# First layer's logits in four 32-row tiles, its PSUM banks shared anew, and each attention's first tile in two halves

## The edit

The first layer's logits use four row tiles of 32 rows (4 heads each), so that a product streams 256 columns instead of 512 and a tile has 8 products instead of 4; both halves of the heads are made at once, in four banks. Two of these banks are lent to the keys and values of the next layer's heads. AC, VW and the first layer's transposes and queries get other banks, so AC and VW no longer share one. The orders of all engines in the first layer's steps are rewritten for that. The norms of four tiles instead of two are taken as one batch ahead of the layer-1 attention, and those of tiles 2 and 3 for layer 2 are done during `pair1`. The first tile of either attention is worked on in two halves of 8 heads with banks of their own, the first half's logits, maximum, subtraction, exponential and division before the last heads' VW; the last step's `vw` and the last `wo0` come later.

```diff
-ROWS = 64
+ROWS = 32
...
-    return TILES + n - 2
...
-BATCHES = ((0, 2), (0, HALF), (HALF, HALF))
-BATCH_END = (2, 2 + HALF, 2 + 2 * HALF)
+    return TILES + n - HALF
...
+BATCHES = ((0, HALF), (0, HALF), (HALF, HALF))
+BATCH_END = (HALF, 2 * HALF, 3 * HALF)
...
-        pT0_ps = s_banks[:, 2, :]
-        q0_ps = [s_banks[:, 3, c * S:(c + 1) * S] for c in range(DC)]
-        vo0_ps = s_banks[:, 2, :]
+        pT0_ps = bank4[:, :]
+        q0_ps = [bank7[:, c * S:(c + 1) * S] for c in range(DC)]
+        vo0_ps = bank4[:, :]
...
-        kT_bank = [bank4[:, :], s_banks[:, 2, :]]
-        vT_bank = [bank5[:, :], s_banks[:, 3, :]]
+        kT_bank = [s_banks[:, 2, :], s_banks[:, 2, :], bank4[:, :]]
+        vT_bank = [s_banks[:, 3, :], s_banks[:, 3, :], bank5[:, :]]
         ac_bank = [[bank6[:, :], bank6[:, :]], [s_banks[:, 0, :], s_banks[:, 1, :]]]
-        vw_bank = [[bank6[:, :], bank6[:, :]], [bank5[:, :], bank7[:, :]]]
-        bqk_bank = [s_banks[:, 3, :], bank4[:, :]]
+        vw_bank = [[bank5[:, :], bank5[:, :]], [bank5[:, :], bank7[:, :]], [bank5[:, :], bank6[:, :]]]
+        first_sx_ps = [[s_banks[:, 0, :], s_banks[:, 1, :]], [bank6[:, :], s_banks[:, 3, :]]]
+        bqk_bank = [bank6[:, :], bank4[:, :]]
...
# ScalarE, a step of the first layer
                 pT0_copy(i, 1)
+                exp0(i, p, 1)
                 ac_copy(h1, bass.ds(h1, 1), w1)
...
                 vo0_copy(i)
-                vw_odd(h2, hp, w2)
                 bqk_copy(i, bass.ds(h1, 2))
+                if next_tile:
+                    exp0(i + 1, 1 - p, 0)
...
# VectorE, a step of the first layer
+                max0(i, p, 1)
                 if not next_tile:
-                    dve.wait_ge(x1_done, 2)
+                    dve.wait_ge(x1_done, HALF)
                     batch_moments(0)
-                if not (first and p == 0):
-                    out0(i - 1, 1 - p)
+                out0(i - 1, 1 - p)
+                sub0(i, p, 1)
                 if next_tile:
+                    bias_v_add(h1, w1, 0)
+                    bias_v_add(h2, w2, 0)
                     masked0(i + 1, 1 - p, 0)
...
                     residual0(i - 1)
-                if next_tile:
+                    vw_even(h1, hp, w1)
+                    masked0(i + 1, 1 - p, 1)
+                    moments0(i - 1)
                     max0(i + 1, 1 - p, 0)
+                    normal0(i - 1)
                     sub0(i + 1, 1 - p, 0)
+                    vw_even(h2, hp, w2)
                 else:
                     batch_normal(0)
...
+                    residual0(i - 1)
+                    moments0(i - 1)
                     normal0(i - 1)
...
+                    first_half(0)
+                    bias_v_add(h1, w1, 0)
+                    bias_v_add(h2, w2, 0)
+                    first_half_weights(0)
...
# TensorE
-            def s0(i, p, c):
-
-                if p == 0 and c == 0:
+            def s0(i, p):
+
+                if p == 0:
                     pe.wait_ge(q0_out, i + DC)
                     pe.wait_ge(kblk_done, i + DC)
-                if isinstance(i, int) and i == 0:
+                if some(i):
+                    pe.wait_ge(sc0_done, DC * i)
+                    pe.wait_ge(kT_out, 2 * i)
+                    pe.wait_ge(vT_out, 2 * i)
+                else:
                     pe.wait_ge(kT0_out, DC)
-                if some(DC * i + c):
-                    pe.wait_ge(sc0_done, DC * i + c)
-                for t in range(RT):
-                    rows_of = slice(t * ROWS, (t + 1) * ROWS)
-                    last = mm(s0_ps[:, t], qT0[rows_of, c, p * P:(p + 1) * P],
-                              kblk[rows_of, c].rearrange("p g t -> p (g t)"))
+                for c in range(DC):
+                    for t in range(RT):
+                        rows_of = slice(t * ROWS, (t + 1) * ROWS)
+                        last = mm(s0_ps[:, t, c * HT * S2:(c + 1) * HT * S2], qT0[rows_of, c, p * P:(p + 1) * P],
+                                  kblk[rows_of, c].rearrange("p g t -> p (g t)"), skip_group_check=True)
                 last.then_inc(s0_mm, 1)
...
+            def first_scores(layer, half):
+
+                n = layer * TILES
+                pe.wait_ge(hT_out, DC * n + DC)
+                pe.wait_ge(ac_out, layer * H + (half + 1) * HP)
+                if layer == 0:
+                    pe.wait_ge(sc0_done, DC * TILES)
+                elif half == 0:
+                    pe.wait_ge(x_done, n)
+                else:
+                    pe.wait_ge(vT_out, LAYERS * H)
+                for c in range(DC):
+                    last = mm(first_sx_ps[layer][half], hT[0][:, c],
+                              AC[:, c, 0, half * HP:(half + 1) * HP, :].rearrange("p h t -> p (h t)"), c, DC)
+                last.then_inc(s_mm if half else half_mm, 1)
+
+            def tile0(b, p, last=False):
...
+                keys(h1, w1)
+                keys(h2, w2)
+                if p:
+                    pe.wait_ge(q0_out, DC * (b + 1 if last else b + 2))
+                turn_back0(i - 1)
                 turn0(i, p, 0)
                 vals(h1, w1)
                 vals(h2, w2)
...
+                turn_o0(i - 1, 1 - p)
+                turn0(i, p, 1)
+                pe.wait_ge(bqk_out, i)
+                ac(h1, w1)
                 if next_tile:
-                    s0(i + 1, 1 - p, 0)
...
+                    s0(i + 1, 1 - p)
                     wo0(i - 1)
...
                 turn0(i, p, 2)
-                vw(h1, w1)
                 if next_tile:
-                    s0(i + 1, 1 - p, 1)
+                    vw(h1, w1)
+                ac(h2, w2)
+                if not next_tile:
+                    first_scores(0, 0)
                 turn0(i, p, 3)
-                ac(h2, w2)
+                if next_tile:
+                    vw(h2, w2)
...
# keys(), first layer: their bank is a logits bank
+                if layer == 0:
+                    pe.wait_ge(sc0_done, h - w % 2 + DC)
...
# attention(layer)
-                pe.wait_ge(ac_out, heads)
+                first_scores(layer, 1)
                 if layer == 0:
                     turn_back0(TILES - 1)
-                first_scores(layer)
-                if layer == 0:
-                    turn_o0(TILES - 1, 1)
-                    wo0(TILES - 1)
-                bias_row(layer)
+                for j in range(2):
+                    vw(heads - 2 + j, SLOTS - 2 + j, 1 if layer else 2)
+                pe.wait_ge(half_pm, 2 * layer + 1)
+                pe.wait_ge(bqk_out, (layer + 1) * HP)
+                half_turn(n0, 0)
                 pair(0, first=True)
```

More of the change, by code:

```diff
@@ L159, in build @@
         fc1 = sb("fc1", [P, DC, F])
+        first_xn = xn[0:2] + [over(f"first_xn{j}", [P, D], "fc1", j * D, F32) for j in range(2)]
         bfc1 = sb("bfc1", [P, FC])
@@ L466, in _ @@
                 x_plus_bias(n - 2, 0)
+            for n in range(TILES + 2, TILES + 4):
+                rstd_of(ln_of1(n), eps1[:])
             with pool.Fori(SLOTS + 1, LAYERS * SLOTS) as r:
@@ L572, in bqk_copy, with first_exp @@
                     .then_inc(bqk_out, 1)
+            def first_exp(layer):
+                act.wait_ge(half_sub, layer + 1)
+                nc.scalar.activation(px[:, 0:HP], px[:, 0:HP], ACT.Exp, scale=SCALE1).then_inc(half_exp, 1)
             def vw_odd(h, hp, w, layer=0):
@@ L618, in tile0 @@
                         hT_out_of(first_hT_ps[n], n, n, 0)
+                pT0_copy(i, 2)
+                if next_tile:
+                    vw_odd(h1, hp, w1)
+                else:
+                    ac_copy(h2, bass.ds(h2, 1), w2)
+                pT0_copy(i, 3)
+                if next_tile:
+                    ac_copy(h2, bass.ds(h2, 1), w2)
+                    vw_odd(h2, hp, w2)
+                else:
+                    first_exp(0)
+                if p == 0 and not last:
+                    q_out(b + 1)
                 vo0_copy(i)
-                vw_odd(h2, hp, w2)
                 bqk_copy(i, bass.ds(h1, 2))
+                if next_tile:
+                    exp0(i + 1, 1 - p, 0)
+                else:
+                    vw_odd(h1, hp, w1, 2)
+                    vw_odd(h2, hp, w2, 2)
             act.wait_ge(kv_cols_done, 2)
@@ L746, in _ @@
                     pair1(2 * r + k, 2 * r + k - HP, 2 * k)
-            for k in range(2):
-                pair1(LAYERS * HP - 2 + k, HP - 2 + k, 2 * k, last=k == 1)
+            pair1(LAYERS * HP - 2, HP - 2, 0)
+            first_exp(1)
+            pair1(LAYERS * HP - 1, HP - 1, 2, last=True)
             attention(1)
@@ L905, in vw_even, with divide, add_bqk, maximum @@
                                       vw_ps(layer, w)[0:S2]).then_inc(vw_even_out, 1)
-            def tile0(b, p, first=False, last=False):
+            def divide(h, done):
+                nc.vector.tensor_tensor(pm[:, h, :], px[:, h, 0:S2], rs[:, h].unsqueeze(2)
```

(134 more changed lines are left out.)

186 lines of the change are left out of this document (63 added, 123 removed).

## What the kernel has to compute

```python
# first layer, hidden_state = x, encoder_hidden_state = ctx_2048
q = hidden_state @ Wq + bq
k = encoder_hidden_state @ Wk + bk
v = encoder_hidden_state @ Wv + bv
q = q.reshape(b, l, KVH, GROUPS, HD).transpose(0, 2, 3, 1, 4)
k = k.reshape(b, s, KVH, HD).transpose(0, 2, 1, 3)
v = v.reshape(b, s, KVH, HD).transpose(0, 2, 1, 3)
scores = jnp.einsum('bkgld,bksd->bkgls', q, k) * scale
scores = scores + encoder_attention_mask[:, :, None, :, :]
attn = jax.nn.softmax(scores, axis=-1)
out = jnp.einsum('bkgls,bksd->bkgld', attn, v)
out = out.transpose(0, 3, 1, 2, 4).reshape(b, l, H)
x = out @ Wo + bo + hidden_state
# layer norm with gamma, beta
...
# twice: x = x + _cross_attention(_layer_norm(x), ctx_2048, ...)
qh = (q_in @ wq + bq).reshape(b, q_len, H, K)
kh = (kv_in @ wk + bk).reshape(b, t, H, K)
vh = (kv_in @ wv + bv).reshape(b, t, H, K)
kh = jnp.concatenate([kh, jnp.broadcast_to(bias_k, (b, 1, H, K))], axis=1)
vh = jnp.concatenate([vh, jnp.broadcast_to(bias_v, (b, 1, H, K))], axis=1)
logits = jnp.einsum('bqhk,bthk->bhqt', qh, kh) / scale
weights = jax.nn.softmax(logits, axis=-1)
ctx = jnp.einsum('bhqt,bthk->bqhk', weights, vh).reshape(b, q_len, H * K)
return ctx @ wo + bo
# then x + gelu(_layer_norm(x) @ w_fc1 + b_fc1) @ w_fc2 + b_fc2
```

## The kernel as it stood

| | before |
|---|---|
| median of 3 runs | 411.73 us (411.49 to 413.86) |
| profiled execution | 411.64 us, span 409.9 us |
| TensorE matmul, weight load busy | 385.1 us (94%), 292.1 us (71%) |
| VectorE, ScalarE, GpSimd busy | 274.3 (67%), 190.0 (46%), 97.0 us (24%) |
| mean granted TensorE clock | 0.988 |
| chain that ended last | TensorE 77%, VectorE 9%, ScalarE 5% |

### One profiled run, no edit

The page is one execution under the profiler, slowest core; times in us unless marked ns, Lnnn a source line. Parts: engine busy times, 40 slices in busy tenths (PEclk is TensorE's granted clock), DMA queues, the critical chain, the costliest instruction groups (busy, mean ns, idle before and its releaser), DMA issues.

```text
span 409.9 us, 6251 instructions
## 1 busy us (share of the span) xinstructions
PE 385.1 (94%) x2052; PEld 292.1 (71%) x2052; DVE 274.3 (67%) x428; ACT 190.0 (46%) x347; POOL 97.0 (24%) x162
## 2 busy tenths in 40 slices
PE   7999999999999898799999999999869899999997
PEld 6667667767676655566678888886536565689987
DVE  0685966968769468879994322325988989857361
ACT  1466666467556632322443556554434234556130
POOL 1030505325133404211111000000253322724100
PEclk8999999999999999899999999999989999999999
DMA  7922023032130220000000445370000000000101
GB/s 256 365 45 82 26 79 104 2 102 59 43 103 18 95 95 1 0 2 0 0 0 2 114 142 153 109 303 0 0 0 2 1 0 0 0 2 2 51 2 51
DMA packets 13061, 24.72 MB, mean 60 GB/s; under 512 B 5744, under 2 KB 7920, under 8 KB 12656
## 3 DMA queue, kind: packets, MB, share of 16 engines
q1 hardware_dynamic: 11952, 24.12, 18.1%
q10 hardware_dynamic: 1088, 0.31, 0.4%
HBM read 23.38 MB, written 1.05 MB: 60 GB/s over the span
## 4 chain that ended last, share of the span: by engine, by line
PE 77%; DVE 9%; ACT 5%; issue 4%; POOL 2%; DMA 2%; ACTq 0%; DVEq 0%; POOLq 0%
PE bank L1166 30%; PE s_banks L1166 27%; PE bank L1450 3%; PE s_banks L1231 3%; DMA hcols<-in_heads_dram 2%; PE s_banks L1171 2%; PE bank L1172 2%; PE bank L1173 2%; PE bank L1171 2%; PE s_banks L1173 2%; PE s_banks L1172 2%; DVE pxm L999 2%; DVE mx L983 1%; DVE sm L990 1%; DVE sx L979 1%
## 5 line engine op out<-in xcount | busy, mean ns | idle before, releaser
L1166 PE MATMUL bank<-VW,pT 128*128 128x256 f32 (+1 forms) x256 | 61.6, 394 | 2.8 <-ACT pT L668 2.2
L1166 PE MATMUL s_banks<-AC,hT 128*128 128x512 f32 (+1 forms) x128 | 57.6, 593 | 0.4 <-DVE sx L1015 0.4
L1166 PEld LDWEIGHTS bank<-VW,pT 128*128 128x128 f32 x256 | 48.9, 197 | 12.3 <-issue 3.2
L904 DVE COPY VW<-bank 64x512 f32 (+1 forms) x32 | 21.8, 682 | 44.5 <-PE bank L1166 44.3
L668 ACT COPY pT<-bank 128x512 f32<-128x512 f32 x32 | 17.6, 588 | 68.6 <-PE bank L1450 68.6
L1166 PEld LDWEIGHTS s_banks<-AC,hT 128*128 128x128 f32 x128 | 24.1, 190 | 24.4 <-issue 23.8
L366 POOL TENSOR_TENSOR ve<-mv,eps 128x1 f32<-128x1 f32 x22 | 4.2, 193 | 149.7 <-DVE mv L791 149.7
L1166 PE MATMUL bank<-ring,vT 128*128 128x256 f32 x128 | 34.3, 390 | 2.7 <-ACT AC L565 2.7
L1166 PE MATMUL s_banks<-ctxT,ring 128*128 128x256 f32 x128 | 32.5, 379 | 0.0
L840 DVE TENSOR_TENSOR scores_sb<-s_banks,mask 128x1024 f32<-128x1024 f32 x16 | 19.5, 1217 | 18.9 <-PE s_banks L1166 18.8
L1166 PE MATMUL bank<-ctxT,ring 128*128 128x256 f32 x128 | 30.5, 381 | 0.0
(11 more groups left out here) (144 smaller groups left out, 795.9 us busy)
## 6 DMA issues: line engine op xcount, KB each, us to landing
ring<-in_heads_dram SPq DMA_DIRECT2D x32, 512.0 KB, 3.5
fc<-in_fc_dram SPq DMA_DIRECT2D x2, 1024.0 KB, 6.1
X<-in_x_tok_dram SPq DMA_DIRECT2D x1, 1024.0 KB, 10.8
out_dram<-X SPq DMA_DIRECT2D x8, 128.0 KB, 1.9
xT<-in_xT_dram SPq DMA_DIRECT2D x1, 768.0 KB, 12.3
w<-in_w_dram SPq DMA_DIRECT2D x1, 640.0 KB, 5.5
rows<-in_rows_dram SPq DMA_DIRECT2D x4, 128.0 KB, 10.2
ctxT<-in_ctxT_dram SPq DMA_DIRECT2D x1, 256.0 KB, 2.8
```

The source lines that it names most:

```text
L904: nc.vector.tensor_copy(VW[rows_to, 0::2, hp, :].rearrange("p b a d -> p b (a d)"), vw_ps(layer, w)[0:S2]).then_inc(vw_even_out, 1)
L1166: return nc.tensor.matmul(out, lhsT, rhs, start=(k == 0), stop=(k == n - 1), **kw)
```

## On the chip

Faster: a run takes 5.3% less time than it did.

| | before | after |
|---|---|---|
| median | 411.91 us (411.49 to 413.86) | 390.07 us (389.9 to 390.16) |
| ratio | | 0.947 (95% interval 0.945 to 0.950) |
| TensorE matmul busy | 385.1 us (94%) | 371.1 us (96%) |
| VectorE busy | 274.3 us | 265.9 us |

What follows compares the result with a forecast made beforehand. The prediction took TensorE to bound the kernel where the change acts, and summed 411.7 - 5 (logits) - 2.7 (shared-bank wait) - 7 (attentions' starts) + 2 (tight chain) = 399 us, range 394 to 405.

Steps and rivals of the forecast that it cites:

- the attentions' starts: Where both attentions start: 7 of 10.7 us of TensorE waits on weights, their copies and the normalised tile go.
- what bounds the kernel: First layer, 30 to 146 us: TensorE, busy 112.0 of 116 us; time moves by what leaves its order and its waits.
- the logits' term: First layer's logits in four 32-row tiles: about 2.2 us a tile becomes 1.5; 0.6 off, 8 tiles, 5 us.
- the wait's term: Next projection's wait on ScalarE's copy of the shared bank: 2.7 us in seven pieces goes, with separate banks.
- the charge of 2 us: Chain from logits over maskings, maximum, subtraction and exponential to next transposes: hardly any slack, so 2 us added.
- the way to a slower kernel: Logits' chain, banks lent to keys, outlasts TensorE by 2.5 us in seven tiles: 416 us; slower by over 1%, 0.03.

## Afterwards

### Why the prediction was right in direction and too small

**The main cause.** The change takes 21.8 us off (411.91 to 390.07, ratio 0.947), of which 13.8 in the first layer ahead of its last step, and 7.8 from there over the attentions' starts. In the first layer TensorE was the limit, 97% busy before and 99.9% after, so each step got shorter by what left TensorE's order: 1.04 us from the logits, about 0.6 from the wait between the two products that had shared a bank, and about 0.4 left over, in which are fewer passages between tile forms and the loop's edge, 2.05 us in all. With the 32-row tiles alone undone the kernel took 396.85 us (+6.8 to 7.4), with AC, VW and the bias products in one bank again 407.06 (+17), with the first halves made late 393.51 (+3.4 to 4), with two tiles' norms put back 392.18 (+2.1 to 2.7). The old order of the engines was not put back by itself.

**Right: what bounds the kernel.** It said that time moves by what leaves TensorE's order. The lead at the start of the first layer's last step is 13.8 us, and 11.5 of it are two pieces read from TensorE's starts: 7.7 from the logits and 3.8 from six waits.

**Wrong: the size of the logits' term, 5 us for 7.7.** The prediction allowed that weight loads of all 128 columns might not hide behind the narrow products, and took 1.5 us a tile, between 1.2 and 1.9. They hide entirely: 16 loads of 184 ns start within 0.6 us, and the block takes 1.08 us, 0.2 us above its streamed columns, as a block of 64-row tiles with half as many loads does. A tile's logits take 1.04 us less (2.12 to 1.08), in all but the first tile, which ran partly at half clock in this execution and took 0.4 less; that makes 7.7 us (when the same kernel was timed once more, its repeat, the first tile took 1.08 us too, which makes 8.3). The trace before gave a sign of it, four loads of 184 ns started within 0.1 us there, and the prediction didn't look at the loads' starts. It also counted the narrow tiles alone, and the change makes one block of two: 0.84 us of the 1.04 are the tiles, 0.20 the single block. One reading behind the term is wrong without harm: it took a full-height product of 512 columns for half of 1.13 us, and in that trace it takes 0.86 (eight instructions start to start in 3.44 us, from 145.67 to 149.11). The two such products of a block would take 1.7 us one behind the other and take 1.06, so they do run side by side. The Trainium skill, "TensorE: Matmul & The Clock Gate", Part 3, "The mechanism", says that a load for a row group that doesn't conflict is pulled ahead of running products, so that tiles overlap, and "TensorEngine Tiling (Array Packing)", Key Properties, that different tiles load and multiply in parallel. The starts agree with both.

**Wrong: the wait's term, 2.7 us for 4.4.** It took the idle time of the row (0.33 to 0.42 us a step). From start to start a wait costs 0.24 us more, as what stands ahead of it and behind it no longer overlaps: 0.57 us for 0.33 named, and with one bank put back 1.32 for 1.08 and 1.49 for 1.25. Seven waits make 2.7 + 7 x 0.24 = 4.4 us; the seventh lies in the last step, so 3.8 of them are in the 13.8. With the one bank put back the new order waits 14.1 us (7.8 for the copy of AC, 6.3 for that of VW) and gives back more than the first layer won.

**Wrong: the charge of 2 us for the chain of the logits.** The prediction feared that the way from a tile's logits over masks, maximum, subtraction and exponential to the next transposes would be too tight. It is as tight as that, and no wait for it is named in these steps. ScalarE's exponential of the next tile, and TensorE's transposes that need it:

```profile
117.47 1.06 ACT L537 ACTIVATE scores_sb<-scores_sb 128x1024 f32<-128x1024 f32 x1 [0.20 <-DVE scores_sb L870]
```

```profile
118.65 0.60 PE L1274 MATMUL bank<-ident,scores_sb 128*128 128x128 f32 x4
```

It ends at 118.53, and the transposes start at 118.65, straight behind those before them. So 0.1 us is left. Where these transposes start late in other steps, by 0.2 us at most, the profile names no wait for ScalarE. The charge had no row behind it.

**These misses make the difference.** The logits gave 2.7 us more than forecast, the six waits 1.1, the charge of 2 us fell away, and 2.3 us are what is left over, in which are the passages between tile forms that the sum didn't have. That is 8.1 us, the gap between the 5.7 us forecast for the first layer and the 13.8 measured. The 2.3 us were not taken apart by a run.

**Right in kind, near in size by luck: the attentions' starts, 7 us for 7.8.** Both halves of the reason hold: making the first halves late costs 3.4 to 4 us, leaving the norms of two tiles in place 2.1 to 2.7. But the prediction took 7 us from 10.7 us of waits for the softmax weights, their copies and the normalised tile, and these fell to 6.2 (3.9 + 2.3 + 0), so by 4.5. Of the other 3.3 us, 1.4 are the granted clock, which no longer falls behind the first attention's start, 0.4 another wait for VectorE at the second start that went, and the rest lies in the first layer's last step and around the waits. The waits for the weights that are left, 3.9 us, are mostly one of 2.7, behind a VectorE multiplication that takes 3.0 us instead of 1.2 beside a GpSimd subtraction.

**Not met: the way to a slower kernel.** It wanted the chain of the logits, with its banks lent to the keys as well, to outlast TensorE's order by 2.5 us a step; the chain ended 0.1 us ahead of it.

### What to carry to other kernels

- Before costing narrower row tiles, read the starts of weight loads in a block that already uses two: here they started closer than one load lasts, and with narrower tiles and twice the loads only the streamed columns counted. Then put the narrow products in one block; a second one cost 0.4 us a step here.
- Price a wait in the limiting engine by start-to-start distances around it, not by the idle time that the row names: here it cost 0.24 us more (0.57 for 0.33). And charge a tight chain only if its end, laid along the new order, passes the start that needs it.
- A bank of its own for a product may matter less for the waits it had than for the order that it allows: the waits for the shared bank were worth 4.4 us in the old order, and sharing it again (with `bqk` as well) cost 17 in the new.

### What the runs showed of the hardware

**Idle time at an attention's start can bring the clock down too.** The granted clock fell from 2.4 to 1.2 GHz behind TensorE's waits of 2.1 us (before, at 165.4), 3.9 us (before, at 300.1; 0.84 on average from 299 to 307) and 2.7 us (after, at 279.7). Windows (mean granted clock is the first number after POOL) of the kernel before,

```profile
167.00:171.00 4.00, 3.53 (x15) 3.18 (x16) 3.93 (x5) 1.88 (x4) 0.00 (x0) 0.62 0.00 0
```

of the kernel after,

```profile
278.00:286.00 8.00, 5.27 (x18) 3.63 (x18) 7.86 (x7) 2.45 (x5) 3.28 (x3) 0.80 0.00 0
```

and of its repeat, with the same wait and no fall:

```profile
278.00:286.00 8.00, 5.15 (x27) 3.78 (x26) 7.83 (x9) 3.69 (x7) 2.48 (x2) 1.00 0.00 0
```

So the same wait brings it in one execution and not in another. The times go with it: beside the experiments, executions of the kernel before differ by 3.7 us, in three groups by mean clock, and those of the kernel after by 1.1. What it costs is less than it slows: from these transposes to the next tile's logits the kernel after takes 6.27 us and its repeat 4.95, but the repeat then waits 1.34 us for VectorE, where the slower one doesn't, and the two profiled executions end 0.8 us apart.

**VectorE and GpSimd held each other up.** A VectorE multiplication of 1.2 us took 3.0 (3.4 with the two tiles' norms put back) when it started during a GpSimd subtraction; when it started first it took 1.23, and the subtraction 3.40 instead of 2.35. The Trainium skill, "SBUF — State Buffer", section "SBUF: two separate sides", says that the two share a port pair as an exclusive lock held for a whole instruction, that a VectorE instruction with two SBUF inputs takes part in it against a GpSimd one that reads SBUF, and that the one that starts second blocks. The rows agree: the second one ends when the first has ended and its own undisturbed time has passed, within 0.15 us (the multiplication at 282.37 for 281.29 + 1.21, the subtraction at 288.11 for 285.88 + 2.35).

**Passing into and out of row tiling costs about 0.1 us each way**: the product ahead of the block took 0.96 us from start to start instead of 0.87, and the one behind it 0.97; one between two blocks took 1.06. The Trainium skill, "TensorEngine Tiling (Array Packing)", Key Properties, says that a change of tiling mode drains TensorE; a cost at each change, as these rows show it, agrees with that.
